# Adjacency GNN layer and masked attention: a later slot for the values, and a new order of loads, copies and splits

### What is the reference?

```python
# layer 0, for each graph and head
row_zero = all(adj == 0, axis=-1);  adj = where(row_zero, 1e-6, adj)
support = (x @ weight) per head;  logits = f1 + f2
w = where(logits >= 0, logits, 0.2 * logits)
masked = w @ adj                       # 512 x 512 x 512, for each head
attn = softmax(where(masked != 0, masked, -inf)), 0 where masked == 0
x1 = layernorm(x + tanh(attn @ support + bias + x @ proj_w.T + proj_b))
# layer 1
q, k, v = relu(x1 @ W + b)
h = clip((q @ k.T) * adj, 0, 9e13) - 9e15 * (1 - adj)
out = layernorm(x1 + softmax(h) @ v)
```

### Which lines change?

- `head_values` goes from slot 5 to 6, `heads_job` from 7 to 8; tanh and residual from 8 to 9, `centre_x1` from 11 to 12, and the late statistics and output one or two slots later. The second turn, which had the later slots already, and the last keep their places. On TensorE `sp0` goes from slot 8 to 5; ScalarE empties `sp0`, `sp1` and `ot` in slots 9, 10 and 11.
- The 1 MB adjacency load of a graph is issued at the end of a turn, ahead of the pair's moves, instead of at the start of the next turn.
- In slots 19 and 0 to 3 ScalarE copies head 3's turned tiles ahead of that slot's exponential. Head 1's four logits stand one each in slots 0 to 3 instead of all in slot 3.
- On GpSimd `cap` stands behind head 2's split instead of ahead of head 1's.
- `bias_v` and `relu_v` stand in slot 19, behind that slot's tile, instead of in slot 18.

```diff
--- before.py
+++ after.py
@@ -46,13 +46,14 @@
 HALVES = 2
 
 UNITS = {4: 0, 8: 1, 12: 2, 16: 3}
-VALUES = 5
-HEADS = 7
+VALUES = 6
+HEADS = 8
 NEXT_HEAD = 3
 SECOND = 1
-SECOND_LATER, LAST_LATER = 1, -2
-
-
+SECOND_LATER, LAST_LATER = 0, -3
+
+
+DENSE_LOGITS = {0: 0, 1: 1, 2: 2, 3: 3}
 LOGITS = {3: ((1, 0), (1, 1), (1, 2), (1, 3)), 4: ((2, 0),), 5: ((2, 1),), 6: ((2, 2),), 7: ((2, 3),),
           8: ((3, 0),), 9: ((3, 1),), 10: ((3, 2),), 11: ((3, 3),),
           14: ((H, 0),), 15: ((H, 1),), 16: ((H, 2),), 17: ((H, 3),)}
@@ -62,13 +63,14 @@
 ROWSUMS = {4: 0, 5: 1, 6: 2, 10: 3}
 ROW_SCALE = 12
 HEAD_SCALE = 2
-TANH = 8
-RESIDUAL = 8
-CENTRE = 11
-LATE_STATS2, END_LATE_STATS2 = 5, 3
+TANH = 9
+RESIDUAL = 9
+CENTRE = 12
+BIAS_V = 19
+LATE_STATS2, END_LATE_STATS2 = 6, 3
 END_STATS2 = {12: ("o3", (0, 1, 2, 3))}
 LAST_STATS2 = {5: ("o0", (0,)), 6: ("o1", (1,)), 7: ("o3", (2, 3))}
-LATE_OUT, END_LATE_OUT, WRITE_OUT = 10, 4, 16
+LATE_OUT, END_LATE_OUT, WRITE_OUT = 12, 4, 16
 
 SLOPE = 0.2
@@ -82,7 +84,8 @@
 
 
 
-NEXT_JOBS = {3: "f2", 8: "sp0", 9: "sp1", 12: "f1"}
+NEXT_JOBS = {3: "f2", 5: "sp0", 9: "sp1", 12: "f1"}
+EMPTIED = {"sp0": 9, "sp1": 10, "ot": 11}
 DENSE_JOBS = {10: "ot", 13: "of"}
 LAST_DENSE_JOBS = {4: "o0", 5: "o1", 6: "o2", 7: "o3"}
 END_DENSE_JOBS = {4: "o0", 5: "o1", 7: "o2", 8: "o3"}
@@ -125,7 +128,8 @@
         if self.prev:
             jobs.update(SECOND_PREV_JOBS if g == SECOND else PREV_JOBS)
         self.job = dict(sorted(jobs.items()))
-        self.emptied_at = {s - (name in AHEAD_JOBS and self.heads): name for s, name in self.job.items()}
+        self.emptied_at = {(EMPTIED.get(name, s) if g > 0 else s) - (name in AHEAD_JOBS and self.heads): name
+                           for s, name in self.job.items()}
         self.side_base = before.side_base + len(before.job) if before else 0
         self.side = {name: self.side_base + i for i, name in enumerate(self.job.values())}
         places = END_PLACES if g >= GRAPHS else PLACES if 0 < g < GRAPHS - 1 else {}
@@ -156,6 +160,10 @@
             return [-lag, 1 - lag]
         at = s - lag + (self.g >= GRAPHS)
         return [at] if self.has_tile(at) and not self.is_moved(at) else []
+
+    def copies_first(self, s):
+
+        return self.dense_moved if s < NB else bool(self.moved) and s == SLOTS - 1
 
     def is_moved(self, s):
 
@@ -395,6 +403,9 @@
             sp.dma_start(wp[:, 0:P], w0).then_inc(s_uv, 16)
             sp.dma_start(uv_row[:, 1, :], v0.broadcast_to([P, P])).then_inc(s_uv, 16)
 
+            def load_adj(graph):
+                sp.dma_start(adj_sb[graph % 2][:], rows(adj, graph)).then_inc(s_adj[graph % 2], 16)
+
             def load_f2(t, h):
 
                 g, q = t.g, 1 - t.p
@@ -454,10 +465,8 @@
                         load(bq_col[:], bq)
                         load(bk_col[:], bk)
                         continue
-                    if t.prev:
-                        sp.wait_ge(s_cap, g)
-                        sp.nop(nofuse=True)
-                    sp.dma_start(adj_sb[q][:], rows(adj, g + 1)).then_inc(s_adj[q], 16)
+                    if g == 0:
+                        load_adj(1)
 
                     sp.wait_ge(*read(t, "f2"))
                     sp.nop(nofuse=True)
@@ -486,6 +495,10 @@
                     move_head_0(t)
                 if t.next:
                     load_f2(t, 3)
+                if g + 2 < GRAPHS:
+                    sp.wait_ge(s_cap, g + 1)
+                    sp.nop(nofuse=True)
+                    load_adj(g + 2)
                 if t.moved:
                     move_pair(t)
                 for graph in [g - 3] * t.late_out + [g - 2] * t.own_out:
@@ -763,9 +776,12 @@
                             logits(t, g + 1, q, 0, b)
                     if t.emptied_at.get(s) in SCALAR_JOBS:
                         side_out(t, t.emptied_at[s])
+                    if t.copies_first(s):
+                        for r in t.due_now(s, LAG_C):
+                            copy_flipped(t, r)
                     if t.has_tile(s):
                         exp_tile(t, s)
-                    if t.job.get(s) == "v":
+                    if s == BIAS_V and t.prev:
                         relu_v(t)
                     if s == (END_LATE_OUT if t.own_out else LATE_OUT) and t.late_out:
                         write_out(g - 3)
@@ -794,7 +810,9 @@
                     if g == SECOND - 1 and s in EARLY_LOGITS:
                         for b in EARLY_LOGITS[s]:
                             logits(t, g + 1, q, 1, b)
-                    if s == NEXT_HEAD and t.heads and g != SECOND:
+                    if s in DENSE_LOGITS and t.heads and t.dense:
+                        logits(t, g, t.p, 1, DENSE_LOGITS[s])
+                    if s == NEXT_HEAD and g == 0:
                         for unit, b in LOGITS[s]:
                             logits(t, g, t.p, unit, b)
                     if s == VALUES + t.later and t.prev:
@@ -804,8 +822,9 @@
                         if t.before.dense_moved:
                             act.wait_ge(s_side, t.before.side["of"] + 1)
                         nc.scalar.copy(headsT_sb[:], headsT[:]).then_inc(s_headsT, 1)
-                    for r in t.due_now(s, LAG_C):
-                        copy_flipped(t, r)
+                    if not t.copies_first(s):
+                        for r in t.due_now(s, LAG_C):
+                            copy_flipped(t, r)
 
         @block.vector
         def _(dve):
@@ -1103,8 +1122,20 @@
             for t in turns():
                 g, q = t.g, 1 - t.p
                 if t.heads:
+                    split(t, 1)
+                if t.late_out:
+
+                    inverse_std(mean_var2, var_eps2, rstd2, s_stats2, s_eps2, s_rstd2, g - 2, centre2)
+                if t.heads:
+                    split(t, 2)
+                if t.prev:
+
+                    inverse_std(mean_var, var_eps, rstd, s_stats, s_eps, s_rstd, g)
+                if t.own_out:
+
+                    inverse_std(mean_var2, var_eps2, rstd2, s_stats2, s_eps2, s_rstd2, g - 1, centre2)
+                if t.heads:
                     if g == 0:
-                        split(t, 1)
                         for b in range(NB):
                             pool.wait_ge(s_adj_first[b], 16)
                     else:
@@ -1114,20 +1145,6 @@
                     pool.nop(nofuse=True)
                     nc.gpsimd.tensor_scalar(cap[t.p][:], adj_sb[t.p][:], 2 * NEG_PENALTY, -NEG_PENALTY, ALU.mult,
                                             ALU.add).then_inc(s_cap, 1)
-                    if g > 0:
-                        split(t, 1)
-                if t.late_out:
-
-                    inverse_std(mean_var2, var_eps2, rstd2, s_stats2, s_eps2, s_rstd2, g - 2, centre2)
-                if t.heads:
-                    split(t, 2)
-                if t.prev:
-
-                    inverse_std(mean_var, var_eps, rstd, s_stats, s_eps, s_rstd, g)
-                if t.own_out:
-
-                    inverse_std(mean_var2, var_eps2, rstd2, s_stats2, s_eps2, s_rstd2, g - 1, centre2)
-                if t.heads:
                     split(t, 3)
                 if g == 0:
                     bias_skip(t, 0, ("first_sp0", "first_sp1"))
```

### What does the profiler show before the change?

How to read it: one execution, slowest core, us unless ns; L and a number is a source line. 1 busy time by engine, 2 the same in 40 slices (tenths; PEclk the granted TensorE clock), 3 DMA queues, 4 the chain that set the end, 5 groups by cost and what they waited for, 6 DMA issues and landing times. The chain is left out here.

```text
span 880.4 us, 13919 instructions
## 1 busy us (share of the span) xinstructions
PE 802.5 (91%) x3904; PEld 565.7 (64%) x3904; DVE 706.1 (80%) x1678; ACT 618.6 (70%) x1342; POOL 571.3 (65%) x450
## 2 busy tenths in 40 slices
PE   5999999998998989999998999989899898989975
PEld 2877667675765757566674756657576575756743
DVE  3668969888897888979888897988889798895654
ACT  5886785857777676876867677675777667686544
POOL 3896577666757667576866757676675776757120
PEclk9999999999999999999999999999999999999988
DMA  4242734647565473745547464564745547452000
GB/s 149 57 76 68 168 104 130 160 109 191 106 141 132 99 192 105 178 113 126 149 112 196 111 154 119 129 160 109 190 114 122 144 106 189 100 124 65 2 13 25
DMA packets 95598, 106.39 MB, mean 121 GB/s; under 512 B 13473, under 2 KB 63777, under 8 KB 95521
## 3 DMA queue, kind: packets, MB, share of 16 engines
q1 hardware_dynamic: 95088, 104.91, 48.9%
q10 hardware_dynamic: 432, 0.59, 0.2%
HBM read 41.55 MB, written 5.18 MB: 53 GB/s over the span
## 5 line engine op out<-in xcount | busy, mean ns | idle before, releaser
L514 PE MATMUL score<-adj_r,w_hi 128*128 128x512 f32 x1024 | 312.1, 426 | 0.6 <-POOL adj_r L1143 0.5
L1069 POOL TENSOR_TENSOR w_lo<-w,w_hi 128x1024 fp32r<-128x1024 f32 x126 | 301.6, 2393 | 10.3
L514 PE MATMUL score<-adj_r,w_lo 128*128 128x512 f32 x1024 | 276.9, 392 | 0.8 <-DVE w_lo L886 0.8
L710 ACT ACTIVATE neg_h<-neg_h,neg_max 128x512 f32<-128x512 f32 x256 | 183.9, 718 | 131.1 <-DVE neg_max L835 131.1
L826 DVE TENSOR_SCALAR zero_pen<-score 128x512 bf16<-128x512 f32 x256 | 175.5, 685 | 114.1 <-PE score L514 114.1
L514 PEld LDWEIGHTS score<-adj_r,w_hi 128*128 128x128 f32 x1024 | 183.6, 189 | 68.2 <-issue 36.3
L514 PEld LDWEIGHTS score<-adj_r,w_lo 128*128 128x128 f32 x1024 | 192.6, 188 | 44.5 <-DVE w_lo L886 1.7
L1062 POOL CAST w_hi<-w 128x1024 fp32r<-128x1024 f32 x126 | 131.1, 1040 | 123.4 <-PE score L514 70.3
L746 ACT ACTIVATE w<-f_all,f,row_scale 128x512 f32<-128x512 f32 x252 | 196.8, 805 | 0.0
L835 DVE CUSTOM_DVE_ANT_0 neg_h<-score,zero_pen 128x512 f32<-128x512 f32 x256 | 169.3, 661 | 7.9 <-DVE zero_pen L826 0.2
L1115 POOL TENSOR_SCALAR cap<-adj_sb 128x2048 bf16<-128x2048 f32 x16 | 30.4, 1897 | 97.1 <-issue 96.9
(11 more groups left out here) (116 smaller groups left out, 970.9 us busy)
## 6 DMA issues: line engine op xcount, KB each, us to landing
pairT<-turned SPq DMA_DIRECT2D x224, 128.0 KB, 2.4
adj_sb<-in_adj SPq DMA_DIRECT2D x15, 1024.0 KB, 6.7
f_all<-f_rows_dram SPq DMA_DIRECT2D x60, 256.0 KB, 9.5
probT<-probT SPq DMA_DIRECT2D x224, 64.0 KB, 2.4
probT<-turned_dense SPq DMA_DIRECT2D x224, 64.0 KB, 2.1
xT_sb<-in_xT SPq DMA_DIRECT2D x16, 256.0 KB, 12.2
x_sb<-in_x SPq DMA_DIRECT2D x16, 256.0 KB, 11.5
out<-out_sb SPq DMA_DIRECT2D x16, 256.0 KB, 2.8
```

Source lines behind the costliest of these rows:

```text
L514: mm = nc.tensor.matmul(score[s % RING][:], part[:, b, i * P:(i + 1) * P], adj_r[t.p][:, b, :], start=(part is w_hi[k] and b == 0), stop=( ...
L710: op = nc.scalar.activation(prob[s % RING][:], neg_h[s % RING][:], ACT.Exp, scale=-1.0, bias=neg_max[t.p][:, i, h:h + 1], accum_out=sums[t ...
L1069: nc.gpsimd.tensor_tensor(w_lo[h % 2][:, part, :], w[h % 2][:, part, :], w_hi[h % 2][:, part, :].bitcast(F32), ALU.subtract).then_inc(s_lo, 1)
```

### How long did it take before?

| | before |
|---|---|
| median time | 874.03 us (873.82 to 874.31, 3 runs) |
| profiled execution: its own time / span | 882.2 us / 880.4 us |
| TensorE (PE) matmul busy | 802.5 us, 91% |
| VectorE (DVE) busy | 706.1 us, 80% |
| ScalarE (ACT) busy | 618.6 us, 70% |
| GpSimd (POOL) busy | 571.3 us, 65% |
| mean granted TensorE clock | 0.99 |
| hardware DMA queue's packets, share of 16 engines | 48.9% |

### What was predicted before the run?

TensorE was taken to bound the kernel, idle 3 to 4 us in a turn of about 52 us. Waits of 47.9 us, less 17 for the centring and 2 left over, gave 29 us saved: 845 us, range 833 to 860.

### What happened to the run time?

New time over old: 1.0089, so slower.

The changed kernel took 883.85 us (median of 14 runs, 879.63 to 888.27). The kernel before, timed beside it, took 876.34 us (14 runs, 871.36 to 882.58). The ratio is 1.0089, with a 95% interval of 1.0062 to 1.0116: slower by 0.9%, where 845 us was forecast.

The account below looks back on a forecast made before the run.

Parts of the forecast that it names:

- the values' wait: TensorE's values waiting for the pair's moves, 18.9 us in all; one slot later, about 2.0 us of products should remove it.
- the wait for ScalarE's copy of the heads: TensorE's turning back of the heads, 15.9 us; the earlier adjacency load and spread logits should remove ScalarE's lateness.
- the bank that TensorE's flips wait for: Third flip's bank, emptied by ScalarE behind slot 19's exponential; copying first should remove the flips' 13.1 us wait.
- a new wait for the centring of x1: TensorE's turning of x1, with centring now behind row_zero: 2.8 us, taken as 1.3 us a turn, 17 us in 13 turns.
- The 1.4 us that the prediction gave back: Most to be regained of the 2.8 us centring wait, as the centring no longer stands ahead of slot 12's work.
- the 2.15 us taken for the row_zero instruction: Length of row_zero from 448.50, counted ahead of the centring in putting x1 ready near 452.3.
- the rival: SyncE's queue: later residual and values delay the x load, then head 0's and the pair's moves; no chance given.

### Why was the prediction wrong?

**The main cause.** The adjacency load of 1 MB now leaves ahead of the moves of heads 1 and 2 (2 MB), whose landing TensorE waits for, and the two share the same DMA engines, which were full at 230 to 272 GB/s where they met. With the load put back behind the moves, and all else as changed, the kernel took 850.5 us; with it ahead, 883.9 us; and in the kernel before, the load's move alone raised 874.1 to 900.1 us. TensorE's waits for the moves went from 18.9 us before to 37.4 us in the changed kernel and 1.9 us with the load put back. Single turns show how: SyncE began to issue the 16 moves 13.7 us before TensorE was ready for the values with the full load ahead, 14.0 us with a quarter of it, and 14.7 us with the load behind; issuing them took 15.1, 11.7 and 10.2 us, and TensorE waited 7.35 us, 1.70 us and not at all.

**The step that failed: the values' wait.** The prediction let the whole 18.9 us go. The values (probabilities times support) stand one slot later, so two products, or 2.0 us, run ahead of them, more than the mean wait of 1.35 us. That held the landing of the moves fixed and shifted only the consumer; the wait came out at 37.4 us. The same change lengthened the queue ahead of the moves: at some 250 GB/s, the middle of the full stretches, 1 MB is an estimated 4.2 us, twice what the slot gives. Waits of up to 7.35 us are longer than this estimate less the slot, so bytes over rate alone does not give their size. The step itself is sound without the load: with it put back, the wait went from 18.9 to 1.9 us.

**The earlier load and the spread logits were to remove the wait for ScalarE's copy of the heads, 15.9 us.** Right in the main. It is gone in the changed kernel, also when only the load is moved in the kernel before, and 11.0 us of it stay when the load alone is put back. So this wait belongs mainly to the load. How much the logits and slots give is not told apart, as ScalarE's own wait for the put-back load is longer than in the kernel before, 42.5 against 28.5 us. But the early load was counted as pure gain: that it would stand ahead of something more urgent was not asked.

**ScalarE's copies ahead of the exponentials were to free the bank that TensorE's flips wait for, 13.1 us.** Right: this wait is gone in the changed kernel, and 13.0 us of it stand when only the load is moved.

**Against it stood a new wait for the centring of x1 on VectorE, 1.3 us a turn, 17 us in all, at worst 2.8 us a turn.** Right in kind, far too large: 6.4 us in the changed kernel, of which 3.55 us fall in one early turn (1.8 us there before); the 11 other waits take 0.18 to 0.49 us. The 1.4 us that the prediction gave back did come: in a steady turn TensorE is ready to turn x1 2.4 us after row_zero starts, where it was 1.0 us before. The rest was the 2.15 us taken for the row_zero instruction, which was not its own length: in the changed kernel its median is 0.89 us, 1.26 us less.

**The clock was not in the sum.** After the longest wait, 7.35 us of idle TensorE, the granted clock was 0.52, the 1.2 GHz level, and matmuls of 0.60 us took up to 1.07 us for some 4 us more. TensorE's busy time shows what it cost: 813.4 us in the changed kernel, 801.9 us with the load put back, 11.5 us for the same matmuls. The Trainium skill says this on the page TensorE: Matmul & The Clock Gate, section "What's actually happening": a gate passes full or half clock by how busy the engine has lately been. The trace agrees: 0.52 behind the 7.35 us, 1.00 again from about 598 us on.

**The sum drawn up again.** From the kernel before to the one with the load put back, the waits in the traces fell by 17.0 (the pair), 13.1 (the flips) and 4.9 us (the heads' copy) and rose by 4.3 us (the centring, 1.8 before and 6.1 after): 30.7 us, against a span shorter by 31.9 us. The traced execution of the kernel before was a long one, 882.2 us; by the medians on one chip the gain is 23.5 us. That both lie near the forecast of 29 us is in part luck: two misses of opposite sign, 11.0 us of the heads' wait that stay and a centring cheaper by 12.7 us, nearly cancel. The load's place gave back 11.0 us, took 35.5 us of waits and 11.5 us of clock: 36.0 us, against 36.9 us in the spans and 33.3 us in the medians, which were not taken side by side. That turns a gain of 2.8% into a loss of 0.9%.

**What the rival was.** The other candidate was the later residual, which gates the x load and what stands behind it in the queue. With that load and its wait moved behind the pair's moves the kernel still took 881.9 us, and 32.1 us of the wait stayed. With only a quarter of the adjacency's bytes in the same place of the queue it took 846.3 us, with 11.6 us of wait. So it is mainly the bytes that delay the moves: 25.8 of the 35.5 us. The queue's wait for `cap` (a tile that GpSimd makes from the adjacency), which also came to stand ahead of the moves, is not the cause: it stands there with a quarter of the bytes too, and in the turn of the longest wait the load was issued 0.1 us behind the transfer before it.

**What stays open.** From the middle of the span on the wait comes in every other turn. The trace shows the pattern: after a turn without a wait the queue reaches the load late, 0.6 to 1.4 us ahead of the pair, and the values wait 5.5 to 7.4 us; after a long wait the queue has caught up, the load gets 6.0 to 6.7 us of its own, and the values do not wait. That one follows from the other was read from the trace and not tested. Nor was it tested why issuing head 0's 16 moves takes 12.8 to 15.0 us in the turns with a wait and 11.1 to 11.9 us in the others.

### What carries over to other kernels?

Moving a transfer is a change for all that stands behind it in its queue and for all that shares the DMA engines at that time. Before a load is pulled forward, look at the stretch it lands in: where the DMA share is near 1 and the transfers behind it are what the bounding engine waits for, add the load's bytes at the rate of that stretch to their landing, and compare the sum with the slack. Take this as the least: here issuing the moves slowed as well. A load with more slack than the moves goes behind them, even if another engine then waits for it: here ScalarE waits 42.5 us for the adjacency, and TensorE 11.0 us for ScalarE in turn, in the kernel that takes 850.5 us. With a quarter of the bytes in the early place, which leaves out transfers that the result needs, the changed kernel took 846.3 us.

### What did the runs show of the hardware?

The clock fell behind every wait for the pair's moves of 3.50 us and more in these runs, but the length of the wait alone does not decide it. Behind the waits of 4.18 to 7.35 us it was low when the values began, and their first matmul took 1.03 us in place of 0.59. Behind one of 3.50 us it fell a microsecond later (0.53 from 277 to 278 us in the changed kernel), and the matmuls there took 1.07 us. Among shorter waits it fell behind one of 2.49 us (0.56 from 381 to 384 us, with only the load moved in the kernel before) and one of 2.32 us (0.50 from 668 to 671 us, with the load put back), but stayed at 1.00 behind 2.95 us in the changed kernel and 2.42 us with a quarter of the adjacency's bytes.

A tiny VectorE instruction can be as long as GpSimd's. In the kernel before, row_zero, 4 elements a partition, started at 448.50 and took 2.15 us, ending at 450.65. GpSimd's timeline of the kernel before in that place:

```profile
448.23 2.40 POOL L1069 TENSOR_TENSOR w_lo<-w,w_hi 128x1024 fp32r<-128x1024 f32 x1
```

That instruction ends at 450.63, within 0.02 us. The Trainium skill has a rule for this, on the page SBUF — State Buffer, section "SBUF: two separate sides": VectorE and GpSimd share a pair of ports, and where an instruction of VectorE needs the pair, whichever of the two starts first holds it for its whole instruction while the other stands. In the changed kernel the same instruction took 0.165 to 1.827 us, with a median of 0.89, depending on where it falls. The trace agrees with the rule, but no run isolated it.
